# Fills in pieces, reordered low parts and stacks, and unread matmul blocks in a fused attention and expert kernel

## The edit

Second-pass slots were filled by two transfers in the first attention stage; now they are filled by twelve, two for each expert from the third on, in the first pass of experts. In the word lists one `f_mid`, one `f_low` and one `stacks` move ahead. TensorE gets matmuls whose result nothing reads (`keep_awake`): 100 after the fourth scatter of the last eight, 32 when the scatters have landed and 8 after the first transposes in each pass of experts, and 36 when the first `X` of the third stage has been loaded.

```diff
 ON_ACT
-    (1, 0): ("f_qk r_logits r_shift e e r_exp f_mid pv_old m_turn f_rsqrt t_tile0 e t_tile1 e pv_new t_turn f_norm"),
+    (1, 0): ("f_qk r_logits r_shift e f_mid e r_exp pv_old m_turn f_rsqrt t_tile0 e t_tile1 e pv_new t_turn f_norm"),
 ON_POOL
-    (0, 0): ("late f_qk pv_old f_res m_turn t_tile0 late t_tile1 pv_new t_turn f_newton f_low late late"),
+    (0, 0): ("late f_qk pv_old f_res m_turn t_tile0 late t_tile1 pv_new t_turn f_low f_newton late late"),
 ON_SP
-    (0, 1): ("t_out f_v t_store stacks f_turn m_turn pv_old pv_new r_turn"),
+    (0, 1): ("t_out f_v stacks t_store f_turn m_turn pv_old pv_new r_turn"),
...
-    def fill_slots(eng, k, c):
+    def fill_slots(eng, k, c, e0=0, e1=E):
         half = slice(HALF * c, HALF * (c + 1))
-        return eng.dma_start(xbuf[k][c].rearrange("(e p r) w -> p e (r w)", e=E, r=RP),
-                             fill[half, :, :].rearrange("p r w -> p (r w)").unsqueeze(1).to_broadcast([HALF, E, RP * ROW]))
+        return eng.dma_start(xbuf[k][c].rearrange("(e p r) w -> p e (r w)", e=E, r=RP)[:, e0:e1, :],
+                             fill[half, :, :].rearrange("p r w -> p (r w)").unsqueeze(1).to_broadcast([HALF, e1 - e0, RP * ROW]))
...
-            if 2 <= i < 2 + TOPK:
+            if i == 2 + TOPK:
                 sp.wait_ge(filled, 1)
-                fill_slots(sp, 1, i - 2).then_inc(zeroed, 16)
-            if i == 2 + TOPK:
                 fill_rows(sp, 1).then_inc(zeroed, 16)
...
             for e in range(2, E):
                 load(e)
                 load_w1(e)
+                if k == 0:
+                    for c in range(TOPK):
+                        e0, e1 = E * (e - 2) // (E - 2), E * (e - 1) // (E - 2)
+                        fill_slots(sp, 1, c, e0, e1).then_inc(zeroed, 16)
...
     def scatter(k, g, rp, s):
...
+            if g % GROUPS_OF_A == PAIRS - 1 and rp == 1 and s == T * TOPK - 1:
+                pool.sem_inc(awake, 1)
...
-        pool.wait_ge(zeroed, 16 * (TOPK + 1))
+        pool.wait_ge(zeroed, 16 * (TOPK * (E - 2) + 1))
...
+        def keep_awake(times):
+            for _ in range(times):
+                mm(PS[:, 5, 0:P], ident_b[:, :], before[:, :])
...
+            pe.wait_ge(awake, k + 1)
+            keep_awake(100)
+            for rp, pairs in enumerate((3 + k * NORMED, 3 + k, 2)):
+                pe.wait_ge(scat[rp], SCATTERED * pairs + (FILLED if rp < 2 else 0))
+            keep_awake(32)
             tokens(0)
+            keep_awake(8)
             for e in range(E):
...
         pe.wait_ge(ks_ones, len(ks) * 16)
+        pe.wait_ge(x_ld[0], 16 * (PAIRS + 1))
+        keep_awake(36)
         before_units(by_query, piece)
```

More of the change, by code:

```diff
@@ L334, in emit @@
     sp_held, dve_held, pool_held, pe_held = (sem(n) for n in ("sp_held", "dve_held", "pool_held", "pe_held"))
+    awake = sem("awake")
     dve_step, act_step, pool_step = sem("dve_step"), sem("act_step"), sem("pool_step")
```

## The computation

```python
x = L0_attn_a_t                                   # 16 x 256 x 128, f32
x = x + attn_a(layernorm(x), W_qkv, b_qkv)        # one head of 128
x = x + ffn(layernorm(x), gate_w, gate_b, W1, b1, W2, b2)
x = x + attn_b(layernorm(x), qw, kw, vw, ow)      # 16 causal heads of 8
x = x + ffn(layernorm(x), ...)                    # the same experts again

def ffn(h):                                       # E=8, FF=512, K=2, CAP=320
    probs = softmax(h @ gate_w.T + gate_b)
    topk_prob, topk_idx = top_k(probs, K)
    for c in range(K):                            # slots of token -> expert, in order
        pos = cumsum(one_hot(idx))[idx] - 1;  keep = pos < CAP
        xbuf = zeros((E * CAP, D)).at[idx * CAP + pos].set(x, mode='drop')
        yb = relu(xbuf.reshape(E, CAP, D) @ W1 + b1) @ W2 + b2
        y += yb[slot of token] * (prob * keep)
```

## Baseline

| what | value |
| --- | --- |
| times of three executions | 637.7, 634.19, 1728.68 us |
| profiled execution, its time and its span | 636.52 us, 634.7 us |
| busy: PE, DVE, ACT, POOL | 521.6 (82%), 405.3 (64%), 341.0 (54%), 317.7 us (50%) |
| granted TensorE clock, 126 to 138 us, and 138 to 141 us | 0.50, and 0.95 |
| granted clock, 539 to 549 us, and 552 to 556 us | 0.50, and 1.00 |
| granted clock, 220 to 232 us, 232 to 236 us, 240 to 264 us | 0.50, 0.76, 0.50 |
| busy share of the transfer engines, 40 to 60 us, 160 to 180 us | 1.00, 0.58 |
| `X` of the first batch lands, first transposes of the third stage | 223.5 us, 226.9 us |

### One profiled run, no edit

How to read it: one execution, slowest core, us unless ns; L and a number is a source line. 1 busy time by engine, 2 the same in 40 slices (tenths; PEclk the granted TensorE clock), 3 DMA queues, 4 the chain that set the end, 5 groups by cost and what they waited for, 6 DMA issues and landing times.

```text
span 634.7 us, 14587 instructions
## 1 busy us (share of the span) xinstructions
PE 521.6 (82%) x4794; PEld 410.8 (65%) x4794; DVE 405.3 (64%) x2358; ACT 341.0 (54%) x775; POOL 317.7 (50%) x401
## 2 busy tenths in 40 slices
PE   4996972069999335999999999999999981599994
PEld 3896962058888322767776767676767661488883
DVE  4797786025454246678888989897888744244542
ACT  5996862022232041678878787877786761122320
POOL 2237577707888700223272736363544235078777
PEclk9998995569999865699999999999999996699998
DMA  3799521026554324334353433344433101265543
GB/s 104 179 299 236 148 61 50 15 64 106 99 86 52 33 61 139 106 102 124 100 149 110 140 121 122 120 136 123 121 111 97 49 20 51 64 106 85 96 53 35
DMA packets 68490, 64.63 MB, mean 102 GB/s; under 512 B 8812, under 2 KB 57573, under 8 KB 68416
## 3 DMA queue, kind: packets, MB, share of 16 engines
q1 hardware_dynamic: 51016, 49.18, 27.6%
q0 software_dynamic: 16336, 13.55, 13.8%
q10 hardware_dynamic: 1064, 0.97, 0.5%
HBM read 35.87 MB, written 30.99 MB: 105 GB/s over the span
## 4 chain that ended last, share of the span: by engine, by line
PE 55%; issue 10%; POOL 10%; DVE 10%; DMA 7%; ACT 4%; SPq 2%; ACTq 0%; POOLq 0%; DVEq 0%
PE PS L1317 49%; PE PS L1314 7%; POOL xbuf L932 5%; DMA xbuf<-xr,sidx 2%; DVE junk L1282 2%; POOL out L947 2%; DMA qk_parts<-parts 2%; DMA qs<-qk_parts 1%; DMA qs<-mpT 1%; SPq L502 1%; DMA xe<-xbuf 1%; DVE abn L1130 1%; POOL res L980 1%; POOL parts L983 1%; ACT px L873 1%
## 5 line engine op out<-in xcount | busy, mean ns | idle before, releaser
L932 POOL DMA_INDIRECT xbuf<-xr,sidx x128 | 125.5, 980 | 97.7 <-DVE sidx L1115 64.1
L1282 DVE CUSTOM_DVE_ANT_0 junk<-PS,causal 128x128 bf16<-128x128 f32 (+1 forms) x512 | 152.8, 353 | 29.9 <-PE PS L1317 27.2
L873 ACT ACTIVATE px<-PS 128x768 f32<-128x768 f32 x128 | 102.0, 803 | 12.7 <-PE PS L1317 12.0
L1317 PE MATMUL PS<-qs,ks 75*128 75x256 bf16 (+1 forms) x512 | 98.2, 251 | 1.2 <-DMA qs<-mpT 1.0
L1317 PE MATMUL PS<-ks,qs 72*128 72x128 bf16 (+1 forms) x512 | 85.5, 258 | 5.0 <-DVE mx L1282 4.2
L801 ACT ACTIVATE hT<-PS,b_sb 128x320 f32<-128x320 f32 x64 | 33.7, 527 | 98.5 <-PE PS L1317 98.5
L1317 PE MATMUL PS<-later,ident_b 128*128 128x128 bf16 x512 | 85.9, 223 | 0.0
L1317 PE MATMUL PS<-w_sb,hT 128*128 128x128 f32 x640 | 81.0, 278 | 0.0
L1317 PEld LDWEIGHTS PS<-w_sb,hT 128*128 128x128 f32 x640 | 76.8, 192 | 5.8 <-DVE hT L1196 3.0
L1317 PE MATMUL PS<-xeT,w_sb 128*128 128x320 f32 x256 | 78.6, 452 | 1.8 <-ACT xeT L795 0.9
L947 POOL DMA_INDIRECT acc<-ye,nums x40 | 61.7, 1543 | 31.7 <-DVE ye L1212 20.7
(11 more groups left out here) (154 smaller groups left out, 927.4 us busy)
## 6 DMA issues: line engine op xcount, KB each, us to landing
ks<-qk_parts SPq DMA_DIRECT2D x31, 288.0 KB
qs<-qk_parts SPq DMA_DIRECT2D x93, 96.0 KB
w_sb<-w SPq DMA_DIRECT2D x24, 256.0 KB
qk_parts<-parts SPq DMA_DIRECT2D x32, 192.0 KB, 2.4
xe<-xbuf SPq DMA_DIRECT2D x28, 131.0 KB
xbuf<-fill POOLq DMA_DIRECT2D x2, 1310.0 KB
xbuf<-fill SPq DMA_DIRECT2D x2, 1310.0 KB, 12.0
X<-x SPq DMA_DIRECT2D x16, 128.0 KB, 2.3
```

The source lines that it names most:

```text
L873: nc.scalar.activation(px[:, n, :, :], PS[:, EXPS + 2 * (n % 2):EXPS + 2 * (n % 2) + 2, 0:SC], ACT.Exp, scale=SCALE).then_inc(e_exp, 1)
L932: nc.gpsimd.indirect_dma_start(out=xbuf[k][s % TOPK], out_offset=bass.IndirectOffsetOnAxis(ap=sidx[:, rp, s:s + 1], axis=0), in_=xr[:, rp, ...
L1282: ins = nc.vector.tensor_tensor_reduce(out=junk[:, half, j, c0:c1], in0=PS[:, SCORES + j % 2, c0:c1], in1=causal[:, c0:c1], scale=1.0, sca ...
L1317: return nc.tensor.matmul(dst, w, x, start=start, stop=stop)
```

## Expected

The prediction had GpSimd issuing scatters back to back in the first stage and TensorE bounding the expert stage. Its terms, 4.5 + 4.0 + 0.5 + 1.0 = 10.0 us from about 636.5, gave 626.5 us, range 621 to 632.

## Timing with the edit

Run time went down by 1.2%.

The changed kernel took 628.13 us (median of three executions, 627.19 to 628.23) against 637.7 us before. The ratio is 0.9875, with a 95% interval of 0.983 to 0.992: faster by 8.0 us on 637, clear of the noise and inside 2%. The ratio is taken from fast executions alone, so that of 1728.68 us is not in it, and it need not be the quotient of two medians (these are 9.6 us apart). The profiled spans are 634.7 us before and 626.3 us after, 8.4 us apart.

The account below looks back on a forecast made before the run.

Parts of the forecast that it names:

- the warm starts: Both expert stages: transposes and eight matmuls start fully warm, 2.8 + 2.6 = 5.4 us; 4.0 us net of late blocks.
- the blocks would end after the tokens had landed: Before both expert stages: 132 unread blocks last 10 us or more, ending up to 1 us late each time.
- The fills: First stage: with second-pass fills moved into the expert stage, GpSimd's gap closes, 4.5 us off the path.
- The pieces cost the expert stage nothing: Expert stage: bound by TensorE, transfer engines 0.54 to 0.63 busy, so the fill pieces cost it nothing visible.
- The 36 blocks: Start of third stage: they fill 3.4 us of idling, may delay the first transposes a little; net 0.5 us.
- Low parts and stacks: Third stage: low parts come about 1.8 us earlier, but TensorE waits only 1.0 and 0.4 us for stacks: 1 us.

## Looking back

### Why the prediction was right, and where its terms missed

The change: the fills of the second pass moved from the first attention stage into the first pass of experts; matmuls whose result nothing reads ahead of both passes of experts (100, 32 and 8) and at the start of the second attention (36); and low parts and stacks a little earlier. The prediction was 626.5 us, 10.0 us less than 636.5, within 2% as the likeliest outcome. Measured were 628.13 us, and 8.4 us between the profiled spans. The sign, the range and the two main mechanisms held. Two of its four terms were not there at all, and part of the closeness is luck: the warm starts gave 0.9 us more than forecast, the other three terms together 2.3 us less.

- **Main cause, the warm starts: forecast 4.0 us, in the trace 4.9 us.** Before, the clock stood at 0.50 when each pass of experts began, and the first eight matmuls took 4.60 and 4.40 us; after they take 2.39 us. From the first transposes to the first full group of matmuls the first pass gained 2.35 us and the second 2.57. With these blocks alone added to the kernel before, the same stretches gained 2.92 and 2.57 us and the kernel took 628.69 against 636.33 us (ratio 0.9884, interval 0.983 to 0.994). The forecast took off up to 1 us for each pass because the blocks would end after the tokens had landed. That step failed. The semaphore that lets the blocks start came with the issuing of the fourth of the last eight scatters and not with its execution: in the first pass the 100 blocks began at 103.20 us, when that scatter was still 13 us from running, ended 12 us before the next blocks, and the clock fell back to 0.50 in between. There they were lost, and the 32 that followed, which ended 0.4 us before the first transposes of the tokens, warmed the engine. In the second pass GpSimd had no such backlog: the blocks began at 526.7 us, and the 132 ended at 537.2 us, 2 us before the tokens. So the blocks did not run late in either pass, and the 1 us taken off for each was not there. Without the 100 blocks the first pass stayed as it was, and the second needed 1.7 us more.
- **The fills: forecast 4.5 us, in the trace 3.7 us.** Before, a scatter issued beside a fill took 10.39 us to land, a later group waited for its buffer, and GpSimd, which bounds the stage, idled 4.49 us. After, the gap is gone and the first tokens are on TensorE 3.67 us earlier; the missing part is the pipeline, which began 0.43 us later, and 0.3 us of ordinary pauses between scatters that stay where the gap was. With the fills moved and nothing else, the stage ended 4.2 us earlier and the lead was still 4.7 us at 481 us, until TensorE's clock sank to 0.62 and 0.70 between 485 and 495 us and some 4 us were lost; the time was only 634.19 against 636.33 us (ratio 0.9975, interval 0.994 to 1.001). By time alone this part is therefore not shown, and the whole change (ratio 0.9875) is hardly ahead of its blocks alone (0.9884). Its cost in the kernel before also varied: with the blocks alone added the gap was 2.06 us. With the fills three pairs later in the same stage, a scatter beside them still took 8.91 us and GpSimd idled 1.60 us, so in the traces only leaving the stage closes the gap. Sent as two whole transfers beside the experts, they gave the same time (627.43 us, ratio 0.9885).
- **The pieces cost the expert stage nothing: held.** The transfer engines were 0.72 and 0.76 busy from 140 to 160 and from 160 to 180 us (before, from 144 to 164 and from 164 to 184 us, 0.59 and 0.62), the experts stayed 9.56 us apart, and the stretch from the first full group to the landing of `X` was 84.64 us after and 84.67 before.
- **The 36 blocks: forecast 0.5 us, found none.** They run at the start of the second attention, when its first `X` has landed. They filled the idle time, and the clock stood at 0.91 from 221 to 223 us, so four matmuls took 1.13 us instead of 2.07. But the transposes began 3.90 us after the landing instead of 3.39, the clock was down again by 234 us, and the first exponentials started 34.3 us after the landing against 34.1 before.
- **Low parts and stacks: forecast 1.0 us, found none.** The stacks come earlier, but TensorE had waited only 1.4 us in all for them and waits 1.0 us now. The old order cost TensorE 1.4 to 2.9 us of such waits in the four kernels that have it and the new one 1.2 us at most, but the third stage was no shorter for it. With the order as before and without the 36 blocks the kernel took 628.46 us (ratio 0.9877 against 0.9875).

What stays open: the third stage starts at half clock and warms 32 to 41 us after the landing of `X`, and from that landing to its last scatter it takes 314.2 to 316.4 us in the profiles without a dip of the clock, with no clear order between the two. The dip in the run with the fills alone cost some 4 us. What sets either moment was not tested, so the split of the time between fills and blocks rests on the traces.

### What to carry to other kernels

Look at the granted clock where a stage of dense matmuls begins after a serial stretch: at half clock the first eight matmuls here cost 2 us each time, and blocks whose result nothing reads bought that back, at 0.1 to 0.2 us of delay, where they ran until shortly before the real work came; blocks that ended 12 us too early were lost. A bulk write that nobody needs soon doesn't belong beside small scatters whose landing frees a buffer; the traces put its price there at a gap of 1.6 to 4.5 us, though the times do not show it. In a stage that TensorE bounds, its size and cut mattered little. A transfer that stands often in the chain of waits may still cost almost nothing: look at the wait of the bounding engine for it, in total, and in more than one profile (1.4 to 2.9 us here).

### What the runs showed of the hardware

- A semaphore increment in GpSimd's program right behind a scatter didn't wait for that scatter: TensorE was released at 103.2 us, and the scatter ahead of the increment ran at about 116.3 us (the last one at 121.43 us, less four steps of 1.28 us), eleven scatters later than the one running. With the blocks alone, and with the fills later in the first stage, it was nine and six scatters. What stayed the same was the distance to the slot numbers of these scatters: TensorE was released 2.3 us after VectorE had written them in all five kernels with the 100 blocks. The Trainium skill, "TensorE: Matmul & The Clock Gate", section "Architectural detail: the array is 16× 32×32, not 1× 128×128", gives GpSimd an engine queue of 8; the eleven scatters here are more than that, and the measurement decides for this kind of instruction.
- With the 100 blocks left out, the same 32 cold blocks (3.57 us each time) were followed by a clock of 1.00 after 5.3 us in one pass and only after about 9 us in the other, with 0.98 us of idle time between the blocks and the transposes there and 0.19 us in the first. In the kernels with the 100 blocks the clock was up 2.8 to 5.6 us after the 32 began in the first pass, and it was at 0.50 in all of them when they began. Whether that idle time or the moment of the start decides wasn't tested.
- One fill of 1310 KB, issued 0.6 us before a scatter, raised its landing from 2.1 to 8.9 us, in one profile; beside other loads as well, such a scatter took 8.7 and 10.4 us.
